# Segment sums by one-hots of 104 columns into PSUM banks of 512 nodes, with node work inside the sparse passes

## The diff under test

- A tile of 128 sorted edges reaches a span of at most 104 nodes whose start is fixed by the tile's number. VectorE makes a one-hot of 104 columns for each tile (in float32): in the first two passes only the last edge of a node has a one, in the third every edge.
- TensorE multiplies the turned-back scan rows (first two passes), or the messages themselves (third pass), with this one-hot, and accumulates feature-major in a PSUM bank of 512 nodes, a band. In the third pass the turn, the scan, the turn back and the keep mask are gone.
- Scanned rows are not stored to HBM, and end rows are not gathered. The root product starts the band's bank in the first two passes, from columns loaded for each band.
- When a band's last tile is in, its node work follows in stages some quarters apart, between the quarters of the pass (13 bands).
- The window products and the turn back have one PSUM bank each in place of two. `keep_of` is loaded by pair in one transfer. The test for the fast path also checks the spans.

```diff
+PER = 17
+WIDE = 104
+BAND_BLOCKS = 4
+BAND = BAND_BLOCKS * P
+BANDS = -(-HI // BAND_BLOCKS)
+TAIL = 14
+KEYS_AT = 7
...
+def reach(tile):
+    return P * (tile // PER) + 8 * (tile % PER) - WIDE // 2
+
+
+def pieces(tile):
+
+    first, end = max(0, reach(tile)), min(P * HI, reach(tile) + WIDE)
+    out = []
+    for g in range(first // BAND, (end - 1) // BAND + 1):
+        a, b = max(first, BAND * g), min(end, BAND * (g + 1))
+        out.append((g, a - BAND * g, a - reach(tile), b - a))
+    return out
...
-                    all_pairs(gather_pair)
-                    nodes(p, (4 * PAIRS, 4 * PAIRS))
...
+                    all_pairs(gather_pair, read_keys if p == 1 else None)
...
+                def begin_band(p, g):
+
+                    n = P * blocks_in(g)
+                    if p > 0 or g >= 2:
+                        pe.wait_ge(s_band_out, BANDS * p + g - 1)
+                    if p < 2:
+                        pe.wait_ge(s_root_in, 16 * (BANDS * p + g + 1))
+                        pe.matmul(band_ps[g % 2][:, 0:n], W["root1" if p == 0 else "root2"][:, :], root_in[:, 0:n],
+                                  start=True, stop=False, skip_group_check=True).then_inc(s_root, 1)
...
+                def to_bands(p, q, rows_in):
+
+                    for t in range(QT):
+                        tile = QT * q + t
+                        for g, at, first, n in pieces(tile):
+                            if tile == FIRST_TILE[g]:
+                                begin_band(p, g)
+                            m = pe.matmul(band_ps[g % 2][:, at:at + n], rows_in[:, q % 2, t * D:(t + 1) * D],
+                                          hot_dst[:, q % 2, t, first:first + n],
+                                          start=False, stop=tile == LAST_TILE[g], skip_group_check=True)
+                    m.then_inc(s_sel, 1)
+
+                def select_ends(p, q):
+
+                    pe.wait_ge(s_evac, QUARTERS * p + q + 1)
+                    pe.wait_ge(s_hot_end, QUARTERS * p + q + 1)
+                    to_bands(p, q, back_of)
...
+                    for s in range(QUARTERS + TAIL):
+                        if s < QUARTERS:
+                            turn(p, s)
+                        for i, k in windows_at(p, s, 1):
+                            count_window(p, i, k, 0)
+                        if LAG <= s < QUARTERS + LAG:
+                            turn_back(p, s - LAG)
+                        if LAG < s <= QUARTERS + LAG:
+                            select_ends(p, s - LAG - 1)
+                        if p == 0 and LAG <= s < QUARTERS + LAG:
+                            count(s - LAG)
+                        if p == 0:
+                            for g in bands_at(p, s, 2):
+                                first_products(g)
...
+                def sum_quarter(q):
+
+                    pe.wait_ge(s_msg, q + 1)
+                    to_bands(2, q, msg_now)
...
+                for s in range(QUARTERS + TAIL):
+                    if s + 3 < QUARTERS:
+                        hidden(s + 3)
+                    for i, k in windows_at(2, s, 1):
+                        count_window(2, i, k, 0)
+                    if s + 2 < QUARTERS:
+                        edge_rows(s + 2)
+                    for i, k in windows_at(2, s, 1):
+                        count_window(2, i, k, 1)
+                    if s < QUARTERS:
+                        sum_quarter(s)
+                    for g in bands_at(2, s, 1):
+                        third_products(g)
...
+                def evacuate(p, q):
+
+                    act.wait_ge(s_back, QUARTERS * p + q + 1)
+                    if p > 0 or q >= 2:
+                        act.wait_ge(s_sel, QUARTERS * p + q - 1)
+                    act.activation(back_of[:, q % 2, :], back1_ps, ACT.Copy).then_inc(s_evac, 1)
...
+                def hots_in_span(q, of):
+
+                    return ve.tensor_tensor(hot_dst[:, q % 2, :, :],
+                                            of[:, QT * q:QT * (q + 1)].unsqueeze(2).to_broadcast([P, QT, WIDE]),
+                                            span_ps[:, 0:WIDE].unsqueeze(1).to_broadcast([P, QT, WIDE]), ALU.is_equal)
...
+                def message(q):
+
+                    i, k, _ = quarter_of(2, q)
+                    if q >= 2:
+                        ve.wait_ge(s_sel, QUARTERS * 2 + q - 1)
+                    hots_in_span(q, flag)
+                    ve.wait_ge(s_w, q + 1)
+                    ve.wait_ge(s_gath[k], 16 * QT * (PAIRS * 2 + i + 1))
+                    ve.tensor_tensor(msg_now[:, q % 2, :], wide_w_ps[q % 2],
+                                     gath[:, k // 4, QT * (k % 4):QT * (k % 4) + QT, :].rearrange("p t f -> p (t f)"),
+                                     ALU.mult).then_inc(s_msg, 1)
```

## The computation

```python
def conv(x, W_msg, W_edge, W_root, b):          # layer 0, twice, leaky_relu after each
    msg = x[src] @ W_msg + edge_attr_32 @ W_edge
    return segment_max(msg, dst) + x @ W_root + b

def layer1(x):
    w = relu(edge_attr_17 @ W1.T + b1) @ W2.T + b2
    agg = segment_sum(w * x[src], dst)
    return relu(x @ Ws.T + bs + agg @ Wn.T + bn)

def layer2(x):                                  # two hops
    for _ in range(2):
        x = segment_sum(norm[:, None] * x[src], dst)
    return x

def layer3(x):
    return segment_sum((x * out_deg ** -0.5)[src], dst) @ weight * in_deg ** -0.5 + bias

x = layernorm(x + conv(conv(x)))
x = layernorm(x + layer1(x))
x = layernorm(x + layer2(x))
x = layernorm(x + layer3(x))
```

## Where the time went without the edit

| what | us |
|---|---|
| median of 3 runs | 5045.48 (5031.46 to 5045.76) |
| the profiled execution's own time | 5055.14 |
| its span | 5053.3 |
| TensorE busy | 4066.7 (80%) |
| TensorE weight loads, overlapping | 2664.4 (53%) |
| GpSimd busy | 2565.4 (51%) |
| VectorE busy | 2237.0 (44%) |
| ScalarE busy | 1004.4 (20%) |
| HBM read, written | 477.96 MB, 216.86 MB |

### Profiler output for the unedited kernel

The page is one execution under the profiler, slowest core; times in us unless marked ns, Lnnn a source line. Parts: engine busy times, 40 slices in busy tenths (PEclk is TensorE's granted clock), DMA queues, the critical chain, the costliest instruction groups (busy, mean ns, idle before and its releaser), DMA issues.

```text
span 5053.3 us, 56868 instructions
## 1 busy us (share of the span) xinstructions
PE 4066.7 (80%) x19316; PEld 2664.4 (53%) x19316; DVE 2237.0 (44%) x5877; ACT 1004.4 (20%) x2108; POOL 2565.4 (51%) x2668
## 2 busy tenths in 40 slices
PE   5776777777567787777865789999988969999999
PEld 4333333333523333333333455666655559999999
DVE  3454555555234454544443455555555452223211
ACT  1100000000112222222223333333333330001111
POOL 4666666665466666666655566666656430000000
PEclk9999999999986556666555766555566559999999
DMA  5433333333334444444432444444434337777776
GB/s 144 121 99 94 99 99 96 97 98 86 73 106 133 130 135 131 133 131 134 125 89 78 117 120 120 121 121 120 121 114 117 103 104 268 267 268 267 266 260 217
DMA packets 287551, 697.91 MB, mean 138 GB/s; under 512 B 91418, under 2 KB 176730, under 8 KB 263514
## 3 DMA queue, kind: packets, MB, share of 16 engines
q1 hardware_dynamic: 82334, 348.36, 20.4%
q0 software_dynamic: 85232, 131.83, 12.9%
q10 hardware_dynamic: 119756, 214.86, 11.8%
HBM read 477.96 MB, written 216.86 MB: 137 GB/s over the span
## 4 chain that ended last, share of the span: by engine, by line
PE 53%; another core or an unknown queue 18%; DVE 15%; issue 9%; ACT 2%; DMA 1%; ACTq 1%; POOL 1%; DVEq 0%; POOLq 0%; SPq 0%
PE banks L1137 17%; PE banks L1041 7%; PE banks L975 6%; DVE scan L1848 6%; PE banks L966 6%; PE banks L1000 6%; PE banks L995 5%; PE banks L1014 5%; DVE hot_lo L1500 4%; DVE hot_hi L1502 2%; PE banks L754 1%; DVE hot_key L1865 1%; DVE hot_src L1867 1%; ACT adj L1365 1%
## 5 line engine op out<-in xcount | busy, mean ns | idle before, releaser
L729 POOL DMA_INDIRECT gath<-table,ids x2496 | 2409.4, 965 | 1384.3 <-issue 700.4
L1848 DVE TENSOR_TENSOR_SCAN scan<-keep_of,scan,banks 96x512 f32<-96x512 bf16 x621 | 791.4, 1274 | 1688.7 <-remote 1037.4
L1137 PE MATMUL banks<-r_parts,adj_in 128*128 128x288 bf16 x7203 | 890.5, 286 | 4.8 <-issue 2.5
L1137 PEld LDWEIGHTS banks<-r_parts,adj_in 128*128 128x128 bf16 x7203 | 883.3, 142 | 7.2 <-DVE r_parts L1548 3.0
L1014 PEld LDWEIGHTS banks<-ident,scan 96*128 96x128 f32 x2496 | 401.8, 223 | 911.3 <-issue 465.8
L1014 PE MATMUL banks<-ident,scan 96*128 96x96 f32 x2496 | 530.6, 360 | 317.7 <-DVE scan L1848 283.9
L1000 PE MATMUL banks<-ea_of,w_edge_of 32*96 32x512 f32 x832 | 775.3, 1028 | 8.9 <-issue 8.5
L1041 PE MATMUL banks<-hot_key,hot_src 128*128 128x392 bf16 x1600 | 548.0, 478 | 232.2 <-issue 168.8
L1351 ACT ACTIVATE back<-banks 128x384 f32<-128x384 f32 x624 | 305.6, 490 | 2033.2 <-remote 943.4
L1865 DVE TENSOR_SCALAR hot_key<-iota_key,key_t 128x392 bf16<-128x392 int16 x1600 | 512.7, 320 | 21.3 <-ACT key_t L1388 21.3
L975 PEld LDWEIGHTS banks<-w_edge_out,hid 97*128 97x128 f32 x1664 | 323.0, 289 | 311.4 <-issue 306.7
(11 more groups left out here) (161 smaller groups left out, 2084.8 us busy)
## 6 DMA issues: line engine op xcount, KB each, us to landing
adj_in<-adjacency SPq DMA_DIRECT2D x147, 1568.0 KB
scanned_rows<-back ACTq DMA_DIRECT2D x624, 192.0 KB
adjacency<-adj ACTq DMA_DIRECT2D x100, 784.0 KB
gath<-table,ids POOLq DMA_INDIRECT x2496
keep_of<-keep_max_d SPq DMA_DIRECT2D x208, 192.0 KB
ea_of<-in_ea_t SPq DMA_DIRECT2D x78, 512.0 KB
keep_of<-keep_sum_d SPq DMA_DIRECT2D x104, 192.0 KB
key_runs<-key_lines ACTq DMA_DIRECT2D x4, 896.0 KB
```

The lines of the kernel that those rows point to most:

```text
L729: pool.indirect_dma_start(gath[:, b, t, :], None, tables[p][:, :], bass.IndirectOffsetOnAxis(ap=ids[:, 1, n:n + 1], axis=0),).then_inc(s_g ...
L1137: m = pe.matmul(sum_ps[:, u, j, :], adj_in[:, a, :, h], r_parts[:, n % 2, h, :, :].rearrange("p k f -> p (k f)"), start=h == 0, stop=h == ...
L1848: ve.tensor_tensor_scan(scan[0:D, b, at:at + Q], keep_of[:, i % 2, CHUNK * b + at:CHUNK * b + at + Q], turn_ps[k % 2], start, keep_op, tak ...
```

## Forecast, written ahead of the run

It took the first two passes as bound by a chain rather than TensorE's sum, whose waits the added products partly fill. 5045 - 320 + 50 + 155 - 115 = 4815 us, range 4480 to 5180, chance of faster 0.76.

## Measured

Change in run time: -2.7%.

The kernel after takes 4913.15 us (median of 10 runs, 4887.02 to 4928.4) against 5045.58 us (10 runs): a ratio of 0.9732, with a 95% interval of 0.9709 to 0.9756. The profiled execution took 4923.0 us, its span is 4921.2 us.

The account below looks back on a forecast made before the run.

Parts of the forecast that it names:

- the main gain: Ends of passes and start: node work moves inside the passes, so some 320 of about 424 us go.
- the terms for the start and for the third pass: Start: perhaps 40 us remain; third pass: 5.8 us a quarter, 115 us less.
- the first two passes together: First two passes: 6.1 and 6.5 us a quarter with the added one-hot products, 50 and 155 us more.
- about 424 us of the span: Start and three pass ends, where end rows are fetched back and node work runs alone, of 5053.3 us.
- a product like them: Row L975: same number of float32 products a quarter, 367.7 us for 208 quarters, 1.77 us each.
- the pace of the gathers: First two passes: GpSimd's own floor about 5.0 us a quarter; TensorE goes past it, to 5.9 and 6.2.
- the chain gets shorter: Third pass: both transposes and scan go, one product comes; TensorE stays about 5.74 us, period 5.8, 115 us less.
- The other side that the forecast named: First two passes: scan's waits stay whole, 736 us added in place of 205, about 5350 us; chance of slower 0.21.
- the forecast's main line: First two passes: the period is a chain; added products hang behind it and can fill part of the scan's 332.4 us waits.

## Review

### Why the prediction was right, and which of its terms were not

The forecast was 4815 us, faster; the kernel took 4913 us, faster by 132 us where 230 were forecast. The direction and the main gain were right; the terms for the start and for the third pass were not. That the sum still came within 100 us is partly luck: the third pass came out 132 us worse than forecast and the start 45 to 50, while the first two passes together came out 91 us better.

**The main cause: node work no longer stands alone between the passes.** Fetching end rows from HBM and the node work took 125.4, 113.9 and 86.0 us after the three passes; now 26.1, 26.5 and 6.9 us lie there. That is 265.8 us. The forecast took about 424 us of the span as neither pass nor hop and expected 20 us to remain at each end and 40 at the start, so that 320 go. At the ends 59.5 us remain, as forecast. The start did not: 85.7 us became 90.4. The root products that stood there are gone, but the first turn now waits for the edge attributes, as this line of TensorE's timeline after the change shows:

```profile
90.40 1.06 PE L1090 MATMUL banks<-ident,gath 128*96 128x128 f32 x4 [55.74 <-DMA ea_of<-in_ea_t]
```

**Half of the gain was given back inside the passes,** which got 27.5, 86.5 and 17.3 us longer; 50, 155 and minus 115 were forecast. One cause is shown, three more are read or partly tried.

- *The window products lost their second PSUM bank.* A product then has to wait until ScalarE has emptied the one bank. With two banks back, and the column numbers for the one-hots read from SBUF to make room, the kernel takes 4841.7 us against 4924.2 beside it, 34.1 us less in the second pass and 48.3 in the third; with the numbers alone moved it takes 4937.4. In the second pass TensorE's wait for ScalarE before this product fell from 152.4 to 73.5 us; in the third it did not fall (72.9 and 95.6), and the gain there came with cheaper products at a granted clock of 0.67 for 0.62. The forecast has no term for the lost bank; the diff shows it, in one line. The Trainium skill (PSUM — Partial Sum Buffer, Terms) says that two engines may not be in one bank and the same 32 partitions at once; no run here shows such a collision. With one bank each product is ordered behind the eviction of the product just before it, with two behind that of the one before that, and the difference is 82.5 us.
- *The head of the second pass got longer.* There TensorE's turn back waits 9.60 and 19.96 us, the first time while degrees and key places are worked out, which was done in the first pass's end before. But TensorE waited there before the change too, 6.01 and 15.11 us (the lines below). The turn of the ninth quarter comes 84.4 us after the pass's first turn, before the change 65.6, so the head has some 19 of the 86.5 us. That is read from the traces alone and was not tried.
- *The turn back lost its second PSUM bank too.* From 200 to 1100 us, in the first pass, TensorE waits 27.1 us for ScalarE to empty it, before the change 3.7. No run gave that bank back, so what it costs is open.
- *The one-hot products* are busy for 953 us, which the forecast met well (1.77 us a quarter from a product like them; they measure 1.53). It took them as work that fills TensorE past the pace of the gathers and partly fills waits. Measured with two window banks, three quarters of them, 560 us of TensorE time, are worth 74 us of the kernel's; four constant products a quarter, put into the first two passes of the kernel before, added 504.8 us of busy time and, in one run, about 36 us.

Where TensorE waited at the head of the second pass before the change:

```profile
1419.71 0.92 PE L1014 MATMUL banks<-ident,scan 96*128 96x96 f32 x4 [6.01 <-DVE scan L1848]
...
1435.74 0.81 PE L1041 MATMUL banks<-hot_key,hot_src 128*128 128x392 bf16 x2 [15.11 <-ACT adj L1365]
```

**The third pass was the step that failed:** "the chain gets shorter. I take 5.8 us, 115 less". The chain did get shorter, by a turn, a scan and a turn back. But the quarter took 6.49 us for 6.35, and the pass 1355.7 for 1338.4: TensorE was busy 5.69 us of the quarter, as before with 5.74, and the pass also paid for the window bank. Even with two window banks it takes 1304 us, 34 less than before the change on another chip, where 115 were forecast. The forecast itself left TensorE at 5.74 us a quarter and took 5.8 for the period, as if TensorE could be busy 99% of it; it was busy 88% after the change and 90% before. That TensorE's work set the period there, and not the chain, is argued from these shares and was not tried by itself.

The other side that the forecast named, 1.77 us more on every quarter of the first two passes and 5350 us, did not come. The products lay in waits, as the forecast's main line had it: from 200 to 1100 us VectorE's wait before the scan fell from 332.4 to 46.7 us. And the old products got cheaper, which it did not have: the edge product went from 1028 to 832 ns, the mean over both passes. So the first pass is only 27.5 us longer. Why it is longer at all is not settled: leaving out three quarters of the products gives back 9 us there, and the turn back's bank was not tried.

### What to carry to other kernels

Work that stands alone between two long stages can be worth spreading into them, even if that adds instructions to the engine that looks fullest: here it gave 266 us at the ends, and the passes, with 953 us of new TensorE work, took 131 of them back. Read the diff for what it takes away as well: a PSUM bank that was lent out cost 82 us, about as much as the 560 us of products that were tried beside it (74 us). Before a busy share is taken as a bound, ask at which clock the engine was busy: work taken away or added can come back as a change of the clock.

### What the runs showed of the hardware

**TensorE's clock moved with its work.** In the kernel with two window banks the granted clock of the third pass was 0.66 from 2900 to 3400 us; with a quarter of the one-hot products it was 0.54, at nearly the same busy share (0.87 and 0.89). The products that were the same in both kernels (edge, hidden, hidden to message, turn, window) were together 308 us dearer with less work beside them, of 560 us that had been taken away. The Trainium skill (TensorE: Matmul & The Clock Gate, Part 1) says that the array's default state is the throttled one and that activity releases it; these rows agree in direction.

**A granted clock of 1.00 on the page need not be the upper level.** Before the change the first pass reads 1.00 throughout, and its edge product took this long:

```profile
388.74 2.02 PE L1000 MATMUL banks<-ea_of,w_edge_of 32*96 32x512 f32 x2
```

After the change the same product stands once in a stretch at 1.00 and once in one at 0.50, by the windows

```profile
1290.00:1296.00 6.00, 6.00 (x57) 4.07 (x56) 6.00 (x11) 1.11 (x3) 0.00 (x0) 1.00 0.00 0
1334.00:1346.00 12.00, 11.61 (x28) 4.79 (x28) 2.98 (x3) 0.00 (x0) 9.06 (x10) 0.50 0.33 87
```

and takes, in TensorE's timeline,

```profile
1290.91 1.09 PE L1093 MATMUL banks<-ea_of,w_edge_of 32*96 32x512 f32 x2
...
1335.41 2.02 PE L1093 MATMUL banks<-ea_of,w_edge_of 32*96 32x512 f32 x2
```

So 2.02 us is the product at 1.2 GHz and 1.09 at 2.4. In the first pass of the kernel before none of its 416 instructions took less than 1004 ns, so that pass ran at 1.2 GHz, whatever its row says. The first pass with two window banks and the products of one tile in four reads 1.00 as well, and there too none took less than 1004 ns, where with all products the shortest took 584. Four executions of that kernel read a mean granted clock of 0.795, 0.662, 0.793 and 0.660 and took 4774.1, 4759.2, 4761.1 and 4785.1 us: the row moved by a sixth, the time by 0.5%. Compare the durations of one product, not the clock's row alone.

**Still open:** some waits have no releaser in the trace (the profile puts them down as remote). From 200 to 1100 us ScalarE waits so for 502.4 us before its copies of the turn back in the kernel before, and for 423.5 us in the kernel after. No run here tells what holds it there.
